# Delta projections of a Perceiver: beta products in two halves, norms widened on ScalarE

### What is the reference?

```python
q = silu(_causal_dwconv(hs @ Wq, conv_w_q))          # 4 taps along the sequence
k = silu(_causal_dwconv(hs @ Wk, conv_w_k))
v = silu(_causal_dwconv(hs @ Wv, conv_w_v))
...
beta = jax.nn.sigmoid(hs @ Wb)                        # 4 heads
...
q = _l2norm(q)                                        # x / sqrt(sum(x*x, -1) + 1e-12)
k = _l2norm(k)
...
A = jnp.where(tri_lo_strict, kb @ jnp.swapaxes(k, -1, -2), 0.0)
...
attn = jnp.where(tri_lo, qi @ jnp.swapaxes(ki, -1, -2), 0.0)
```

### What was edited?

The 32 beta products (each two matmul instructions) were issued in one run between the projections of block 0 and those of block 1. Now 16 positions stand there, and the other 16 behind the projections of block 1 and the sums of block 0; the semaphore is counted to 2. The copy that widens the norms moves from VectorE, where it stood behind the reciprocal, to ScalarE: in a step with more blocks to fetch it stands between the SiLUs of k and q, in the last ones and for block 0 behind the root.

```diff
--- before.py
+++ after.py
@@ -883,9 +883,16 @@
                     act.wait_ge(projected[c], n + 1)
                     nc.scalar.activation(conv[c][:, s, :, :], pV[c][:, :, :], ACT.Copy, scale=cw[c][:, TAPS - 1:TAPS]).then_inc(conv_begun[c], 1)
 
-            def silus(n, s):
+            def widen(n):
+                act.wait_ge(inverted, n + 1)
+                need(act, norm_spread, n)
+                nc.scalar.activation(norm_x[:, :, :, :], bcast(norm[:, :, :], 3, HD), ACT.Copy).then_inc(norm_ready, 1)
+
+            def silus(n, s, norms=False):
                 need(act, unit_ready, n - 1)
                 for c in ORDER:
+                    if norms and c == "q":
+                        widen(n - 1)
                     act.wait_ge(conv_step[c], LAGS * (n + 1))
                     src = conv[c][:, s, :, :].rearrange("p b t -> p (b t)")
                     dst = m.vT[:, bass.ds(n * BLK, BLK)] if c == "v" else act_qk[:, s, SIDE[c], :]
@@ -902,14 +909,17 @@
                 if norms:
                     roots(n + 1)
                 if front:
-                    silus(n + 2, s)
+                    silus(n + 2, s, norms)
+                elif norms:
+                    widen(n + 1)
 
             for n in range(2):
                 first_taps(n, n)
                 silus(n, n)
-            act.wait_ge(beta_sum, 1)
+            act.wait_ge(beta_sum, 2)
             nc.scalar.activation(m.beta[:, :, :].rearrange("b h t -> b t h"), pB, ACT.Sigmoid).then_inc(beta_done, 1)
             roots(0)
+            widen(0)
             steps(act, step)
 
         @block.vector
@@ -933,9 +943,6 @@
             def invert(n):
                 dve.wait_ge(rooted, n + 1)
                 nc.vector.reciprocal(norm[:, :, :], norm[:, :, :]).then_inc(inverted, 1)
-                dve.wait_ge(inverted, n + 1)
-                need(dve, norm_spread, n)
-                nc.vector.tensor_copy(norm_x[:, :, :, :], bcast(norm[:, :, :], 3, HD)).then_inc(norm_ready, 1)
 
             def units(n, s):
                 dve.wait_ge(norm_spread, n + 1)
@@ -1017,12 +1024,16 @@
                 if norms:
                     spread(n + 1)
 
+            def betas(positions):
+                for t in positions:
+                    last = nc.tensor.matmul(pB[:, t, :], lhsT=env.xlnT[:, t::S], rhs=wb[:, :], start=True, stop=True)
+                last.then_inc(beta_sum, 1)
+
             project(0)
-            for t in range(S):
-                last = nc.tensor.matmul(pB[:, t, :], lhsT=env.xlnT[:, t::S], rhs=wb[:, :], start=True, stop=True)
-            last.then_inc(beta_sum, 1)
+            betas(range(S // 2))
             project(1)
             sums(0, 0)
+            betas(range(S // 2, S))
             pe.wait_ge(beta_done, 1)
             spread(0)
             steps(pe, step)
```

### What does the profiler show before the change?

How to read it: one execution, slowest core, us unless ns; L and a number is a source line. 1 busy time by engine, 2 the same in 40 slices (tenths; PEclk the granted TensorE clock), 3 DMA queues, 4 the chain that set the end, 5 groups by cost and what they waited for, 6 DMA issues and landing times. The chain is left out here.

```text
span 1843.9 us, 57497 instructions
## 1 busy us (share of the span) xinstructions
PE 1407.4 (76%) x21290; PEld 1069.0 (58%) x21290; DVE 1234.5 (67%) x3816; ACT 985.4 (53%) x2563; POOL 608.1 (33%) x622
## 2 busy tenths in 40 slices
PE   3888898888778727888638999689988953098990
PEld 2666666666565614444416996456657841098980
DVE  5798898989749784576643554646667887166662
ACT  3888888888547316565312552268556742055550
POOL 2455455455112003333114004212106610660606
PEclk7999999999769858899769999789999976599995
DMA  6133233222000400000091111236100003132313
GB/s 160 49 81 85 71 73 92 71 71 60 11 12 2 172 1 1 2 1 1 18 244 42 48 47 44 82 118 184 46 5 2 0 1 96 51 99 58 100 57 91
DMA packets 129312, 112.95 MB, mean 61 GB/s; under 512 B 17832, under 2 KB 118000, under 8 KB 129008
## 3 DMA queue, kind: packets, MB, share of 16 engines
q1 hardware_dynamic: 122992, 97.85, 19.5%
q0 software_dynamic: 6144, 12.60, 2.3%
HBM read 84.17 MB, written 26.25 MB: 60 GB/s over the span
## 5 line engine op out<-in xcount | busy, mean ns | idle before, releaser
L479 ACT ACTIVATE a_prob<-a_prob,a_bias 128x256 f32<-128x256 f32 x512 | 253.1, 498 | 14.4 <-DVE a_score_l L562 14.2
L542 DVE CUSTOM_DVE_ANT_0 a_prob<-a_pS,a_mask_f 128x256 f32<-128x256 f32 x512 | 186.2, 420 | 31.0 <-PE a_pS L671 21.2
L443 POOL TENSOR_TENSOR a_spreader<-a_share,a_qmask 128x512 f32<-128x512 f32 x64 | 65.8, 1048 | 195.7 <-DVE a_share L579 195.7
L436 POOL TENSOR_SCALAR a_mask_f<-a_mask_i 128x1028 f32<-128x1028 int32 x32 | 118.9, 3715 | 5.1 <-issue 2.5
L671 PE MATMUL a_pS<-a_ctxT,a_q_heads 32*32 32x256 f32 x4096 | 99.4, 396 | 24.6 <-DVE a_top L542 12.5
L2118 POOL DMA_INDIRECT f_rows<-f_slots_out,f_slot x64 | 62.8, 980 | 123.7 <-issue 71.4
L682 PE MATMUL a_pA<-ident,a_prob 128*128 128x128 f32 x512 | 95.7, 309 | 7.7 <-ACT a_probT L488 4.8
L682 PEld LDWEIGHTS a_pA<-ident,a_prob 128*128 128x128 f32 x512 | 71.5, 208 | 49.0 <-issue 46.7
L479 ACT ACTIVATION_READ_ACCUMULATOR a_prob<-a_prob,a_bias 128x1 f32 x512 | 97.4, 190 | 0.0
L569 DVE COPY a_probT<-a_pB 128x512 f32<-128x512 f32 x128 | 88.1, 688 | 4.8 <-PE a_pB L686 4.6
L1994 ACT ACTIVATE f_own_gate<-f_gate 128x352 f32 x80 | 39.5, 496 | 91.3 <-PEq L1721 70.4
(11 more groups left out here) (526 smaller groups left out, 4101.5 us busy)
## 6 DMA issues: line engine op xcount, KB each, us to landing
a_mask_i<-in_mask_Bx1xSxS_ik SPq DMA_DIRECT2D x128, 128.5 KB, 4.3
a_ctx_n<-in_ctx SPq DMA_DIRECT2D x32, 512.0 KB, 4.4
c_ctx_n<-in_ctx SPq DMA_DIRECT2D x16, 512.0 KB, 4.0
xln<-in_ctx SPq DMA_DIRECT2D x16, 512.0 KB, 3.9
f_slots_in<-zero SPq DMA_DIRECT2D x20, 256.0 KB, 3.2
f_rows<-f_slots_in SPq DMA_DIRECT2D x80, 64.0 KB, 1.8
f_slots_out<-f_res SPq DMA_DIRECT2D x80, 64.0 KB, 1.6
e_slots_in<-zero SPq DMA_DIRECT2D x10, 256.0 KB, 3.2
```

Source lines behind the costliest of these rows:

```text
L436: nc.gpsimd.tensor_scalar(mask_f[:, s, :, :], mask_i[:, o, :, :], 0.0, MASKED, ALU.is_equal, ALU.mult).then_inc(maskf_ready, 1)
L443: last = nc.gpsimd.tensor_tensor(spreader[:, w, :, :], bcast(share[:, s, w, :], 2, S), bcast(qmask[:, :], 1, BG), ALU.mult)
L479: last = nc.scalar.activation(prob[:, s, b, g, :], prob[:, s, b, g, :], ACT.Exp, bias=bias[:, s, m:m + 1], scale=SCALE, accum_out=total[:, ...
L542: last = nc.vector.tensor_tensor_reduce(prob[:, s, b, g, :], pS[:, g, e, :], mask_f[:, s, b, 0:KC * P], 1.0, LOWEST, ALU.add, ALU.max, top ...
```

### What were the times without the change?

| what | value |
|---|---|
| time, median of 3 runs | 1844.62 us (1844.26 to 1848.11) |
| profiled execution, its own time | 1845.79 us |
| span of its profile | 1843.9 us |
| PE busy | 1407.4 us (76%) |
| DVE busy | 1234.5 us (67%) |
| ACT busy | 985.4 us (53%) |
| POOL busy | 608.1 us (33%) |

### Faster or slower?

| kernel | median | lowest to highest | runs |
|---|---|---|---|
| before | 1846.77 us | 1842.78 to 1848.11 | 13 |
| changed | 1839.37 us | 1837.38 to 1845.10 | 13 |

A forecast was written before the change was run, and what follows sets the result against it. The prediction took the chain through TensorE as the new limit in the steady blocks. Its terms, -4.7 + 1.3 - 2.4 = -5.8 us, gave 1838.8 us; it expected 1839.0, within 1833.5 to 1844.0.

The forecast's parts named there:

- The opening: From the first projection to the first transposes: halved beta products let the sigmoid follow 5.0 us earlier; -4.7 us in all.
- the longer widening: First widening of the norms, in the opening: estimated 1.0 us on ScalarE against 0.69 on VectorE, giving 0.3 us back.
- TensorE's work is the same: In the opening: TensorE's work does not change, so the second half of the beta products ends near 534 us.
- The blocks of the loop: Steady blocks: the first loses 1.5 us, the others win or lose about 0.3 each; together +1.3 us.
- the chain through TensorE as the new limit: Steady blocks: transposes wait for table load, SiLU of k and widening; next three projections, then sums, wait for transposes; +1.3 us.
- The rival that the prediction named: Eight blocks each pay 1 us between reciprocal and transposes, the end's gap stays: 1847.9 us; chances: same 0.27, slower 0.09.
- the other blocks win or lose only some 0.3 us each: Steady blocks after the first: each wins or loses about 0.3 us, within the +1.3 us for the blocks together.
- The end: Last block's sums: most of TensorE's 3.83 us wait closes, q's convolution being 0.6 us earlier relative to the transposes' release; -2.4 us.

### Why was the prediction right in the sum and off in two terms?

The stage runs from the first projection to the end of the Gram products, 108.5 us in the trace of the kernel before. Each of its eight blocks has its transposes of the widened norms on TensorE; the opening lasts until the first of them, the blocks of the loop from the first to the seventh, the end from the seventh on. Stretches are differences of starts, each from one traced execution.

The main cause: in the opening, 13.8 us of beta products stood on TensorE ahead of the second block's projections, and the second block's convolutions, its SiLUs and the sigmoid of beta, which all the rest of the stage waits for, stood behind them. With the products cut in two (16 positions ahead of the second projections, 16 behind them), each half runs on TensorE while VectorE does the convolutions of one block. With this cut alone the kernel took 1839.13 us against 1845.58 (by the ratio of the runs 6.1 us less), as much as with the whole change (5.7 us less, 4.1 to 7.4); with the widening on ScalarE alone it took 1846.89 against 1845.58, a ratio of 1.0005 (0.9996 to 1.0014), which is no change.

**The opening: right in mechanism, 1.5 us too small.** The prediction let the second half of the beta products end near 534 us and the sigmoid follow 5.0 us earlier than before; with the longer widening, 4.7 us less. Counted from the first projection in each trace, the sigmoid came 6.53 us earlier, and the first transposes 6.18. The step that failed is "TensorE's work is the same". In instructions it is, but not in time: in the kernel before, the second projections ran wholly at the granted clock of 0.50 (1.2 of 2.4 GHz), and in the changed kernel's trace the clock rose while they ran, so that the projections took 4.22 us instead of 5.27 and the sums 1.84 instead of 2.13. The busy time by stretch (length, busy time of PE, PEld, DVE, ACT and POOL, then the granted clock, the share of DMA and GB/s), first the second projections of the kernel before:

```profile
526.50:531.80 5.30, 5.30 (x7) 2.22 (x8) 1.47 (x2) 1.37 (x2) 0.00 (x0) 0.50 0.00 1
```

Then the changed kernel: the later part of the first half of the beta products, the projections up to 0.81 us before their end, and the rest of them with the sums:

```profile
514.08:517.48 3.40, 3.40 (x17) 3.40 (x17) 3.00 (x5) 1.58 (x3) 0.80 (x1) 0.50 0.02 2
517.48:520.98 3.50, 3.50 (x7) 1.61 (x7) 0.60 (x1) 0.95 (x2) 1.23 (x2) 0.53 0.01 3
520.98:523.48 2.50, 2.50 (x19) 2.02 (x18) 1.63 (x4) 1.37 (x2) 0.00 (x0) 1.00 0.01 3
```

That this part of the gain isn't sure to come is shown by the kernel that only puts the widening ahead of the SiLU of k. Up to the first transposes it has the same instructions, and there the clock stayed down through the projections:

```profile
517.74:521.24 3.50, 3.50 (x6) 1.58 (x6) 0.59 (x1) 0.98 (x2) 1.26 (x2) 0.50 0.01 3
521.24:523.74 2.50, 2.50 (x7) 1.31 (x6) 0.87 (x2) 1.09 (x2) 0.00 (x0) 0.51 0.01 3
```

Its opening took 27.36 us, 4.85 less than before. So in these traces 4.85 us of the opening's gain come with the order of the work alone, close to the 4.7 that were predicted, and 1.33 us with the moment at which the clock rose. What decides that moment isn't shown. The Trainium skill, in "TensorE: Matmul & The Clock Gate", section "What's actually happening", says that the number of matmuls that run at the lower clock differs from run to run of the same kernel; the two openings of 26.03 and 27.36 us, of two kernels with the same instructions up to there, fit that.

**It is the halving, not the mere delay.** With all beta products behind the second projections the opening took 32.35 us, as before the change (32.21), and the kernel 1846.05 us against 1845.07, a ratio of 0.9996 (0.9983 to 1.0009). Then TensorE stands idle for 4.94 us under the first convolutions, and the sigmoid waits 8.71 us for the run of beta products.

**The blocks of the loop: right up to the sixth transposes, then 1.2 us too small.** The prediction took the chain through TensorE as the new limit, since the transposes now stand behind a table load, the SiLU of k and the widening, and the next projections and sums behind the transposes: 1.5 us lost in the first block, then some 0.3 either way, 1.3 together. Measured up to the sixth transposes: 1.31 us lost, 1.41 in the first block and -0.10 in the other four together (from 0.64 won to 0.41 lost). VectorE, which was busy for 45.62 of 47.20 us from the second to the seventh transposes before, was no longer the limit: in the longer blocks of the changed kernel it was busy for 8.56 of 9.98 us. The rival that the prediction named, a full 1 us lost in each of the eight blocks, did not come about. Putting the widening directly behind the root, ahead of the SiLU of k, cut TensorE's wait for it in one block from 1.67 to 0.51 us, and the blocks' distances from 8.94 and 9.98 us to 8.44 and 9.30 where the clock stayed up for all or most of the block, which shows that the place of the widening set them. The table load itself took 1.28 us. The Trainium skill, in "ScalarE: Activation LUTs", section "What ACT_TABLE_LOAD costs", gives 1.28 us for it, as here, and a drain of 1.38 us more. In this trace the load starts 0.01 us after the end of the root (560.25, 0.29 long, then the load at 560.55) and the next function 0.02 us after the load's end (1.28 long, then the SiLU at 561.85), so the drain isn't seen and the measurement decides.

The step that failed is that the other blocks win or lose only some 0.3 us each: from the sixth to the seventh transposes 10.48 us passed instead of 9.26. In the kernel before the granted clock had stayed at 1.00 from the second transposes to the seventh. Here the sixth transposes started after TensorE had waited 2.71 us for the widening, and ran at half the clock. From their start to the projection of q took 3.34 us, against 1.79 at the same place one block earlier: the 1.55 us between them are more than the 1.22 that the prediction missed. The timeline line, and the stretches ahead of it and with it:

```profile
582.39 1.97 PE L1002 MATMUL b_pU<-ident,b_norm_x 128*128 128x128 f32 x8 [2.71 <-ACT b_norm_x L889]
```

```profile
572.40:582.40 10.00, 7.28 (x159) 5.67 (x159) 8.58 (x15) 7.64 (x10) 2.03 (x3) 0.99 0.00 1
582.40:585.80 3.40, 3.40 (x11) 2.49 (x12) 2.50 (x5) 1.26 (x2) 1.22 (x2) 0.53 0.00 0
```

With the widening alone moved the same place showed the same (2.70 us of waiting, then 3.30 us at 0.54, and 10.42 us between these transposes). That the wait brought the clock down wasn't tried by itself, and a long wait isn't needed for it. With the widening ahead of the SiLU of k the clock fell near 561.4 us, though TensorE had been busy for all of the 3 us from 558 to 561 and its longest wait in that block was 0.51 us; it fell again between 588 and 589 us, in a block whose one longer wait, 1.29 us, lay 6 us back. The stretches around the first of these falls:

```profile
553.80:562.20 8.40, 7.79 (x137) 5.40 (x137) 7.57 (x14) 6.63 (x10) 2.04 (x2) 0.94 0.01 2
562.20:568.20 6.00, 5.90 (x34) 3.74 (x35) 6.00 (x11) 4.75 (x6) 2.04 (x2) 0.51 0.01 3
```

What brings the clock down in the loop stays open.

**The end: right in size.** Predicted were 2.4 us less, because the sums of the last block come earlier relative to its predecessor's transposes; measured were 2.61, and TensorE's wait for the last squares fell from 3.83 to 1.24 us. Counted from the root ahead of the seventh transposes, q's last convolution ended 1.14 us earlier (3.72 us after the root's start instead of 4.86) and the transposes started 1.45 us later (3.22 instead of 1.77); the prediction had 0.6 us for the first of these and no size for the second. The widening thus costs 2.53 us in the blocks and gives 2.61 back at the end, which is why moving it alone changed nothing, though VectorE was freed of eight copies of 0.69 us.

**The sum** of -5.8 us lies beside the measured -6.26 in the stage and -5.7 by the times of the runs, but two terms were off, by 1.5 and by 1.2 us, in opposite directions. That the sum came so close is luck; that the halves carry the gain is not.

### What carries over to other kernels?

Look in the opening of a pipelined stage for a long run of work on an in-order engine that is needed late but issued early: split so that each piece fills the engine's idle time under another engine's work, it costs little (the sigmoid here still waited 1.49 us for the second piece), while wholly early or wholly late the opening took the same 32 us. Before taking work off the engine that is busiest in a stretch, ask what has to be done next with its product: a copy that moves to an engine with idle time can still come later there, behind a table load and another block's work, and hand its saving back through the engine that waits for it. And read the parts: a sum that fits can hide two terms that cancel.

### What was not expected of the hardware?

The pace of the beta products doesn't follow the granted clock. Thirty-two matmul instructions of 4 columns took 6.88 us in the first half and 7.07 in the second, and all 64 took 13.82 us in the kernel before, 0.21 to 0.22 us each; in the first half 15 of them fell on 3.00 us at a clock of 0.99 and 17 on 3.40 us at 0.50. The projections of 512 columns (two instructions each), in contrast, followed each other by 0.86 to 0.93 us at full clock and by 1.71 to 1.85 at half. And by the profile TensorE was busy throughout the first half while its granted clock fell from 0.99 to 0.50 (the columns as in the stretches above, ending with the granted clock, the share of DMA and GB/s):

```profile
511.00:514.00 3.00, 3.00 (x15) 3.00 (x15) 2.63 (x5) 1.97 (x2) 0.25 (x2) 0.99 0.12 8
514.00:517.50 3.50, 3.50 (x18) 3.50 (x17) 3.08 (x6) 1.60 (x3) 0.82 (x1) 0.50 0.02 2
```
